# A two-layer graph network: the order of work in its last expert stage

### What is the reference?

```python
def _L1_ffn_ref(x, Wr, br, W1, b1, W2, b2, gamma, beta):
    ...
    logits = jnp.mean(x, axis=1) @ Wr + br
    routing_weights = jax.nn.softmax(logits, axis=-1)
    capacity = float(math.ceil(N * CAPACITY_FACTOR / E))
    expected_loads = routing_weights.sum(axis=0) * (N / B)
    scale = jnp.where(expected_loads > capacity, capacity / expected_loads, 1.0)
    routing_weights = jax.nn.softmax(routing_weights * scale, axis=-1)
    rw_tok = jnp.broadcast_to(routing_weights[:, None, :], (B, S, E)).reshape(N, E)
    top_w, top_i = jax.lax.top_k(rw_tok, K)          # K = 2
    top_w = jax.nn.softmax(top_w, axis=-1)
    xf = x.reshape(N, D)
    h = jax.nn.gelu(jnp.einsum('nd,edf->enf', xf, W1) + b1[:, None, :], approximate=False)
    y = jnp.einsum('enf,efd->end', h, W2) + b2[:, None, :]
    w_dense = jnp.zeros((N, E), x.dtype).at[jnp.arange(N)[:, None], top_i].add(top_w)
    out = jnp.einsum('ne,end->nd', w_dense, y).reshape(B, S, D)
    out = _layer_norm(out + x, gamma, beta)
    return out
...
x = x + _L1_ffn_ref(_layernorm(x, axis=-1)[None], ...)[0]
```

### What does the change do?

The two best experts are found from the scores of the second softmax, shifted to have the maximum one, ahead of the wait for ScalarE's exponential; the search writes the numbers directly as integers. SyncE reads the first expert's number and issues its W1 and b1 loads before it reads the second number; each expert's b1 has a semaphore of its own. ScalarE computes one throw-away Gelu before it waits for the biases. TensorE does the hidden product of chunk c + 2 between the second products of chunks c and c + 1, up to chunk 7; chunk 8 comes after the second product of chunk 7. VectorE adds beta to x ahead of each chunk and folds the four last passes over a chunk into two. The last tile takes its root from ScalarE and one Newton step. Two semaphores of an earlier stage's loads are merged into two others, with the counts to match.

```diff
-            chosen = [sp.value_load(eidx[0:1, k:k + 1], min_val=0, max_val=EX1 - 1) for k in range(2)]
-            for k, e in enumerate(chosen):
+            chosen = []
+            for k in range(2):
+                e = sp.value_load(eidx[0:1, k:k + 1], min_val=0, max_val=EX1 - 1)
+                chosen.append(e)
                 sp.dma_start(W1c[:, k], ffn1_W1[bass.ds(e, 1)]...).then_inc(sem(f"w_ffn1_in{k}"), 16)
-            w = sem("b_ffn1_in")
-            for k, e in enumerate(chosen):
                 sp.dma_start(colb[:, k * J1 // 2:(k + 1) * J1 // 2],
                              ffn1_b1[bass.ds(e, 1)].rearrange("a (j p) -> p (a j)", p=P),
-                             allow_slow_non_contiguous=True).then_inc(w, 16)
+                             allow_slow_non_contiguous=True).then_inc(sem(f"b_ffn1_in{k}"), 16)
...
-                    pool.wait_ge(sem(f"counts_in{i % LANDED}"), 16 * (i // LANDED + 1))
+                    pool.wait_ge(sem(f"panel{i % LANDED}"), panel_count(T - 1 - i % LANDED) + 16 * (i // LANDED + 1))
...
-            act.wait_ge(sem("b_ffn1_in"), 32)
+            nc.scalar.activation(top[32:33, 0:1], top[32:33, 0:1], ACT.Gelu)
...
+                    if c == 0 and j % (J1 // 2) == 0:
+                        act.wait_ge(sem(f"b_ffn1_in{j * 2 // J1}"), 16)
...
+            act.wait_ge(sem("asked"), KV_ASK + T + 4)
+            nc.scalar.sqrt(ln[:, 1, T - 1:T], ln[:, 0, T - 1:T]).then_inc(sem("answered"), 1)
...
+            def choose():
+                link(V.tensor_scalar(near_one, lg, s1, 1.0, ALU.subtract, ALU.add))
+                link(V.max(out=v8, in_=near_one))
+                V.max_index(out=eidx[0:1, 0:8].bitcast(U32), in_max=v8, in_values=near_one).then_inc(sem("routed"), 1)
+                dve.wait_ge(sem("routed"), CHOSEN)
+
-            def softmax8(k):
+            def softmax8(k, beside=None):
                 link(V.tensor_reduce(s1, lg, AX, ALU.max))
                 V.tensor_scalar(e8, lg, s1, None, ALU.subtract).then_inc(sem("asked"), 1)
+                if beside is not None:
+                    beside()
                 dve.wait_ge(sem("answered"), KV_ASK + T + k)
...
-            softmax8(2)
+            softmax8(2, choose)
             link(V.max(out=v8, in_=p8))
-            link(V.max_index(out=eidx[0:1, 8:16].bitcast(U32), in_max=v8, in_values=p8))
-            link(V.tensor_copy(top[0:1, 56:64], eidx[0:1, 8:16].bitcast(U32)))
-            V.tensor_copy(eidx[0:1, 0:8], top[0:1, 56:64]).then_inc(sem("routed"), 1)
...
+            def add_shift(c):
+                a, b = 3 * c, min(3 * c + 3, T)
+                return V.tensor_tensor(x_sb[:, a:b, :], x_sb[:, a:b, :], wB[:, 0:D].unsqueeze(1).to_broadcast([P, b - a, D]), ALU.add)
...
+                add_shift(c)
                 link(V.tensor_tensor(rows[:, a:b, :], rows[:, a:b, :],
...
+                if c == T // 3:
+                    link(V.bn_stats(stats[:, a, :], rows[:, a, :]))
+                    link(V.bn_aggr(mv[:, a, :], stats[:, a, :]))
+                    V.tensor_scalar(ln[:, 0, a:b], mv[:, a:b, 1], EPS, None, ALU.add).then_inc(sem("asked"), 1)
+                    link(V.scalar_tensor_tensor(result[:, a, :], rows[:, a, :], mv[:, a, 0:1], bcast[:, :], ALU.subtract, ALU.mult))
+                    dve.wait_ge(sem("answered"), KV_ASK + T + 4)
+                    link(V.reciprocal(ln[:, 2, a:b], ln[:, 1, a:b]))
+                    newton(ln[:, 2, a:b], ln[:, 0, a:b], ln[:, 3, a:b])
+                    V.scalar_tensor_tensor(result[:, a, :], result[:, a, :], ln[:, 2, a:b], x_sb[:, a, :], ALU.mult, ALU.add)\
+                        .then_inc(sem("out_ready"), 1)
+                    continue
...
-                    last = V.tensor_scalar(result[:, t, :], rows[:, t, :], mv[:, t, 0:1], ln[:, 2, t:t + 1],
-                                           ALU.subtract, ALU.mult)
+                    last = V.scalar_tensor_tensor(result[:, t, :], rows[:, t, :], mv[:, t, 0:1], bcast[:, :], ALU.subtract, ALU.mult)
                 link(last)
-                v = result[:, a:b, :]
-                link(V.tensor_tensor(v, v, bcast[:, :].unsqueeze(1).to_broadcast([P, b - a, D]), ALU.mult))
-                link(V.tensor_tensor(v, v, wB[:, 0:D].unsqueeze(1).to_broadcast([P, b - a, D]), ALU.add))
-                V.tensor_tensor(v, v, x_sb[:, a:b, :], ALU.add).then_inc(sem("out_ready"), 1)
+                for t in ts:
+                    last = V.scalar_tensor_tensor(result[:, t, :], result[:, t, :], ln[:, 2, t:t + 1], x_sb[:, t, :], ALU.mult, ALU.add)
+                last.then_inc(sem("out_ready"), 1)
...
+            expert_hidden(0)
+            expert_hidden(1)
+            for c in range(6):
+                expert_rows(c)
+                expert_hidden(c + 2)
+            expert_rows(6)
+            expert_rows(7)
+            expert_hidden(8)
+            expert_rows(8)
```

More of the change, by code:

```diff
@@ L297, in panel_count @@
         def panel_count(k):
-            mine = (T + 1 - k % 2) // 2
-            return 16 * (LOADS * (k // 2 + 1) if k < T else LOADS * mine + k // 2 + 1 - mine)
+            return 16 * LOADS * (k // 2 + 1)
         def prepared(j, t):
@@ L392, in load_counts @@
                 sp.dma_start(counts[:, i % LANDED, 0:(b - a) * CB * P].rearrange("p (s n) -> p s n", n=CB * P), near)\
-                    .then_inc(sem(f"counts_in{i % LANDED}"), 16)
+                    .then_inc(sem(f"panel{i % LANDED}"), 16)
             sp.wait_ge(sem("zeros_stored"), 16 * ZP)
@@ L1558, in _ @@
             link(V.tensor_tensor(lg, banks[7][0:1, 0:EX1], rowb[0:1, 512:520], ALU.add))
-            def softmax8(k):
+            near_one = top[0:1, 56:64]
+            def choose():
[4 more added lines that the diff above has]
+            def softmax8(k, beside=None):
                 link(V.tensor_reduce(s1, lg, AX, ALU.max))
                 V.tensor_scalar(e8, lg, s1, None, ALU.subtract).then_inc(sem("asked"), 1)
+                if beside is not None:
+                    beside()
                 dve.wait_ge(sem("answered"), KV_ASK + T + k)
@@ L2099, in _, with expert_hidden @@
             pe.wait_ge(sem("self_taken"), T)
-            i = 0
-            for c in range(9):
+            def expert_hidden(c):
                 n = 384 if c < 8 else P
                 for j in range(J1):
+                    i = c * J1 + j
                     if i >= 4:
@@ L2112, in _, with expert_rows @@
                     last.then_inc(sem("h1_done"), 1)
-                    i += 1
-                pe.wait_ge(sem("h1_taken"), i)
+            def expert_rows(c):
+                n = 384 if c < 8 else P
+                pe.wait_ge(sem("h1_taken"), (c + 1) * J1)
                 if c == 0:
```

### What does the profiler show before the change?

How to read it: one execution, slowest core, us unless ns; L and a number is a source line. 1 busy time by engine, 2 the same in 40 slices (tenths; PEclk the granted TensorE clock), 3 DMA queues, 4 the chain that set the end, 5 groups by cost and what they waited for, 6 DMA issues and landing times.

```text
span 2101.2 us, 32193 instructions
## 1 busy us (share of the span) xinstructions
PE 1784.4 (85%) x10457; PEld 1462.3 (70%) x10457; DVE 1227.2 (58%) x3636; ACT 817.2 (39%) x2637; POOL 1042.2 (50%) x1063
## 2 busy tenths in 40 slices
PE   3467768799989998784866999999999999987997
PEld 3442647688877877683755778887889877874765
DVE  7988759799988987775357423332212443333454
ACT  7440655689866665530434211121122311112121
POOL 0666688788877777105566333444444354440000
PEclk8569677777679999865988999999999999998999
DMA  9999942522269998914875423233333233321000
GB/s 323 364 364 361 311 81 2 127 3 2 2 167 347 349 351 231 358 31 139 237 200 96 127 89 103 79 88 99 108 109 91 76 100 101 88 67 53 16 18 21
DMA packets 271898, 308.75 MB, mean 147 GB/s; under 512 B 88092, under 2 KB 210496, under 8 KB 271739
## 3 DMA queue, kind: packets, MB, share of 16 engines
q1 hardware_dynamic: 161450, 262.05, 37.3%
q0 software_dynamic: 65504, 14.80, 8.8%
q10 hardware_dynamic: 44784, 29.93, 4.7%
HBM read 179.36 MB, written 127.34 MB: 146 GB/s over the span
## 4 chain that ended last, share of the span: by engine, by line
PE 46%; POOL 21%; DMA 11%; issue 8%; SPq 8%; DVE 6%; ACT 1%; POOLq 0%; DVEq 0%
POOL adj L537 19%; PE bank L2077 17%; DMA adj<-edgeF 8%; SPq L357 6%; PE bank L2109 4%; PE key_banks L2124 4%; PE key_banks L1933 3%; PE bank L2065 3%; PE bank L1808 3%; POOL x_sb L569 2%; PE key_banks L1985 1%; PE key_banks L1941 1%; PE key_banks L1955 1%; PE key_banks L1994 1%; PE key_banks L1948 1%
## 5 line engine op out<-in xcount | busy, mean ns | idle before, releaser
L537 POOL DMA_INDIRECT adj<-edgeF x391 | 606.9, 1552 | 239.5 <-issue 162.7
L580 POOL CAST count_ring<-xT 128x512 fp32r<-128x512 f16 (+1 forms) x525 | 306.7, 584 | 431.6 <-PE bank L2077 395.9
L2077 PE MATMUL bank<-count_ring,hparts 128*128 128x512 f32 (+2 forms) x2100 | 499.6, 382 | 0.0
L2077 PEld LDWEIGHTS bank<-count_ring,hparts 128*128 128x128 f32 x2100 | 373.8, 188 | 53.3 <-issue 3.1
L1808 PE MATMUL bank<-rows,xT 128*128 128x256 f32 x1250 | 278.8, 385 | 36.5 <-DVE xT L1186 36.3
L1808 PEld LDWEIGHTS bank<-rows,xT 128*128 128x128 f32 x1250 | 239.1, 193 | 75.9 <-DVE xT L1186 38.5
L1698 PE MATMUL key_banks<-ident,edgeF 128*128 128x128 f32 x832 | 170.4, 390 | 110.6 <-DVE accF L1019 54.5
L1698 PEld LDWEIGHTS key_banks<-ident,edgeF 128*128 128x128 f32 x832 | 160.6, 296 | 127.0 <-DVE accF L1019 68.0
L1019 DVE SCALAR_TENSOR_TENSOR accF<-key_banks,edgeF,oh 128x128 bf16<-128x128 f32 (+6 forms) x272 | 157.1, 639 | 27.4 <-ACT accF L721 19.4
L707 ACT ACTIVATE gF<-key_banks,edgeF 128x1024 bf16<-128x1024 f32 x96 | 101.7, 1110 | 72.8 <-PE bank L1718 70.9
L788 ACT ACTIVATE accF<-hT 128x128 f16<-128x128 f32 x325 | 98.2, 305 | 71.1 <-DMA hT<-adj 71.1
(11 more groups left out here) (451 smaller groups left out, 3082.1 us busy)
## 6 DMA issues: line engine op xcount, KB each, us to landing
adj<-hT SPq DMA_DIRECT2D x25, 3200.0 KB, 30.1
hT<-adj SPq DMA_DIRECT2D x26, 1600.0 KB
vals<-adj SPq DMA_DIRECT2D x24, 1600.0 KB
xT<-adj_c SPq DMA_DIRECT2D x60, 640.0 KB, 4.2
xT<-adj_c SPq DMA_DIRECT2D x45, 480.0 KB, 3.6
adj_c<-accF ACTq DMA_DIRECT2D x125, 160.0 KB
xs_d<-oh SPq DMA_DIRECT2D x14, 512.0 KB, 5.6
xT<-in_L_ffn_W SPq DMA_DIRECT2D x112, 64.0 KB
```

Of the source, the lines that this page charges most:

```text
L537: pool.indirect_dma_start(adj, bass.IndirectOffsetOnAxis(ap=idx[:, u:u + 1], axis=0), sums[:, u, :], None, compute_op=ALU.add).then_inc(se ...
L580: nc.gpsimd.tensor_copy(count_ring[:, q % SLOTS, 0:n * P].rearrange("p (s n) -> p s n", n=P), counts[:, i % LANDED, 0:n * CB * P].rearrang ...
L2077: last = mm(o[f][:, 0:seen], hparts[:, d, part * D + f * P:part * D + (f + 1) * P], count_ring[:, (T * n + d) % SLOTS, 0:seen], start=Fals ...
```

### How long did it take before?

| what | value |
|---|---|
| median of 3 runs | 2100.33 us (2099.68 to 2101.51) |
| the profiled execution's own time | 2102.91 us |
| its span in the trace | 2101.2 us |
| mean granted TensorE clock over the span | 0.884 |
| busy: TensorE, VectorE, ScalarE, GpSimd | 1784.4, 1227.2, 817.2, 1042.2 us |
| the chain's shares at lines 2109 and 2124 (the two products of the stage) | 4% each |

### What was expected?

TensorE was taken to set the pace where the change acts, until the last two chunks end on VectorE and a store. 1.6 + 5.3 + 4.0 = 10.9 us off 2100.3 gave 2089.4 us, range 2086.5 to 2093.0.

### What happened to the run time?

Run time stayed within half a per cent, down by 0.39%.

| | before | after |
|---|---|---|
| median, 6 runs each | 2102.32 us (2099.68 to 2104.06) | 2093.60 us (2091.01 to 2096.99) |
| profiled execution / its span | 2102.91 / 2101.2 us | 2093.40 / 2091.7 us |
| ratio, 95% interval | | 0.9961 [0.9948, 0.9974] |

The kernel is 0.39% faster by the ratio, which is 8.2 us; the medians lie 8.7 us apart, and the interval is 5.5 to 10.9 us. The forecast was 10.9 us off 2100.3.

A forecast was written before the change was run, and what follows sets the result against it.

The forecast's parts named there:

- The earlier choice: Ahead of the first expert weight load: softmax, two casts and one number's read leave the path; load starts 1.6 us earlier.
- The gaps: TensorE's waits for the last Gelu at eight chunks all go, filled by the next chunk's hidden product: 5.3 us.
- The end: VectorE from chunk 7's products to the last result, 15.1 us: chunk 7 saves 1.8, the last tile 2.2, together 4.0 us.
- TensorE's last products just ahead of VectorE's need: At the stage's end, TensorE's last products should end just before VectorE wants them; no separate size given.
- The way to slower: TensorE without pauses gets nine tenths of its clock; 176 us grow by 19, kernel takes 2109 us; slower: chance 0.02.
- The base: The kernel's time before the change, 2100.3 us, from which the forecast took its 10.9 us.

### Why was the prediction right in direction and wrong in size?

The forecast was 10.9 us off 2100.3, 2089.4 us, and no more than 2093.0. Measured were 2093.6 us against 2102.3, a gain of 8.7 us (5.5 to 10.9). In the traces, counted from one event ahead of the stage to the last result, the change saves 7.7 us. The main cause of the gain is VectorE's shorter end, 3.8 us of these. TensorE's new order is worth a net 2.6 and the earlier choice of the experts 1.8, and 0.45 are lost again in the first product. The main cause of the shortfall is a new wait that the order itself makes. With a third bank, which takes this wait away, the kernel took 2087.4 us.

A chunk is three tiles of 128 nodes. Chunks and tiles are counted from 0, so tile 23 is the last of chunk 7, and chunk 8 has a single tile.

**The earlier choice: right.** The forecast had the first weight load 1.6 us sooner, because two casts and the second number's read leave the path. From the common event to the first expert product it took 20.98 us instead of 22.82, 1.84 less, of which the load's own landing gave 0.16 (3.58 against 3.74). The forecast left out that the first product then takes longer. With the old order put back and all else changed, the first hidden product took 13.64 us, against 13.20 in the kernel before. In both it began at a granted clock of 0.50, and the clock reached 1.00 some 6.2 and 5.3 us later (estimates from the granted clocks of its stretches). Whether the earlier start or chance made that difference is not shown.

**The gaps: this step failed.** It said that with the next chunk's hidden product put between, all eight waits of TensorE for the last Gelu go, 5.3 us, and it put no new wait in the sum. The waits of chunks 0 to 7 did go; in the row that the forecast read, the eighth wait is chunk 8's, which stays at 0.5 us, while chunk 0's of about the same length as the others stands in another row. But nothing is put between the second products of chunks 6 and 7: behind chunk 6 no hidden product of a full chunk is left, and the new order runs the two one after the other. Until then VectorE had 20.7 us for a chunk, the time of its two products; here the next tiles come at once. VectorE's program normalises chunk 6 before it adds the tiles of chunk 7, and from its last addition of chunk 6 until it had taken tile 21 out of its bank it needed 9.7 us (2060.63 to 2070.32). Tile 23 needs that bank, because the second products go to two banks in turn. TensorE ran tiles 21 and 22 in 6.9 us, stood for 2.86, was granted a lower clock (0.69 over the tile), and took 5.42 us for tile 23 instead of 3.45. Together that is 4.8 us given back: chunk 7's second product ended at 2075.78 instead of 2060.60 + 10.36 = 2070.96.

Taking the wait away shows it. With a third bank for the second products and all else as in the change, the stretch from the first expert product to the end of chunk 7's second product fell from 174.35 to 169.46 us, and the kernel took 2087.41 us, 0.9925 [0.9911, 0.9938] of before, where the change reaches 0.9961 [0.9948, 0.9974]. With chunk 8's small hidden product moved into the pause, and two banks as in the change, the clock stayed at 1.00 and the stretch was 173.14. With TensorE's old order put back and the rest of the change kept it was 176.92, so the order as it stands is worth 2.6 us and not 5.3.

The same step also missed something on the good side. Between the old order and the new one with the third bank, all else as in the change, lie 176.92 - 169.46 = 7.5 us, not 5.3: a second product that follows its predecessor without a gap takes 10.36 us, one that starts after a wait 10.63, and that is 0.27 us at each of seven chunks. So the order brought more than was forecast and the new wait, 4.8 us, took most of it back.

How much of the 4.8 us another execution pays is open. The 2.86 us of standing follow from VectorE's work; the 2.0 us of the lower clock were seen in the one profiled execution, and elsewhere in this program a pause of 2.28 us was followed by a lower clock in one profile of six.

**The end: right, a little less.** The forecast was 4.0 us off VectorE's work from the end of chunk 7's products to the last result; it is 3.76 (15.11 to 11.35). Chunk 7's folded passes gave 1.36 us instead of 1.8, and the last tile 2.39 instead of 2.2. A folded pass with three inputs was reckoned at some 0.36 us per tile, as the passes before it (1.07 for three); three take 1.29 us, 0.43 each. ScalarE's table load for the last tile's root, 1.28 us, ran from 2079.76, ahead of the wait for it, which ended at 2085.3, as expected. VectorE's part alone, on the kernel before, shortened this end to 11.35 us as well. Its median was 1.3 us below that of the kernel before, and the interval of 0.2 to 6.3 us cannot settle the size in the whole time.

**TensorE's last products just ahead of VectorE's need: right for chunk 8, never asked for chunk 7.** Chunk 8's second product ended at 2083.52 and VectorE added it from 2084.00. The same question, put to tile 23 and its bank, would have found the wait.

**The way to slower, a lower clock in a kernel without pauses: not so.** Such a kernel was to be granted nine tenths of its clock, a figure that the author assumed and that no run shows. From 1936.5 to 2050.2 us TensorE was busy throughout, at 1.00; so it was in the kernel before from 1260 to 1523 us, also at 1.00. In the stage the clock fell where a pause had come, not where one had gone.

**The base.** The sum was taken off the median of three runs, 2100.33 us; over six it is 2102.32. Of the 4.2 us between forecast and measurement 2.0 are this and 2.2 the smaller gain. Either alone would have left the time below 2093.0, so the base, which is chance and no step of the argument, has its share in the miss. The median's gain (8.7) is 1 us more than the stage's (7.7), within its interval. The part ahead of the stage ended anywhere from 1878.8 to 1882.4 us in six profiled kernels; what sets that, and whether the merged semaphores of the earlier loads have any share in it, was not tried.

### What carries over to other kernels?

When products are reordered to close gaps on one engine, go through the new order pair by pair, the last pairs above all, and ask of each tile which buffer it needs and when the engine that empties it will have done so; a consumer with plenty of time on average can be late exactly where two of its bursts now meet (here 9.7 us of VectorE's work met 6.9 us of products). A wait that comes once in a stage is worth a buffer if one lies idle: here one free bank gave 4.8 us, more than the whole net gain of the order. Compare stages from a common event when the part ahead of them varies by more than the effect.

### What did the runs show of the hardware?

Behind a pause of 2.86 us TensorE lost 2.0 us more (5.42 us for tile 23, where a tile of the chunk before took 3.45): its granted clock, 1.00 before, was 0.97 over the first microsecond after the pause, then 0.50 for three, 0.82 over the next and 1.00 from 2075.4 on; the 0.69 over the tile is the mean of these. The row of the pause itself stands at 1.00, so the fall came after the work had restarted. The pauses of 0.66 us at each of chunks 1 to 7 in the kernel before cost no clock; it was 1.00 over all those chunks (1930 to 2081.5 us).

A pause of about this length does not always bring the fall. Some 350 us earlier every one of the six profiled kernels has a pause of 2.27 or 2.28 us, in which TensorE waits for VectorE ahead of the same product. In the changed kernel's profile the clock was 0.50 for three microseconds behind it, in the kernel before it stayed at 1.00 (for each kernel the pause first, then the rows behind it; window: us; PE, PEld, DVE, ACT and POOL busy; granted clock; DMA share; GB/s):

```profile
1714.30:1716.60 2.30, 0.03 (x1) 0.00 (x0) 2.07 (x6) 0.00 (x0) 1.91 (x4) 0.95 0.43 74
1716.60:1717.60 1.00, 1.00 (x4) 0.90 (x5) 0.00 (x0) 0.27 (x3) 0.00 (x0) 0.50 1.05 389
1717.60:1718.60 1.00, 1.00 (x4) 0.81 (x3) 0.00 (x0) 0.36 (x4) 0.00 (x0) 0.50 0.27 96
1718.60:1719.60 1.00, 1.00 (x3) 0.77 (x3) 0.00 (x0) 0.00 (x0) 0.47 (x1) 0.50 0.00 0
...
1717.40:1719.70 2.30, 0.03 (x1) 0.00 (x0) 2.08 (x6) 0.00 (x0) 1.93 (x4) 1.00 0.37 71
1719.70:1721.00 1.30, 1.29 (x7) 1.10 (x8) 0.00 (x0) 0.63 (x4) 0.00 (x0) 1.00 1.01 374
1721.00:1722.00 1.00, 1.00 (x6) 0.89 (x5) 0.00 (x0) 0.00 (x0) 0.62 (x1) 1.00 0.02 5
1722.00:1723.00 1.00, 1.00 (x6) 0.79 (x5) 0.84 (x2) 0.00 (x0) 0.00 (x0) 1.00 0.00 0
```

In the other four profiles it stayed at 1.00 too. So the length of a pause did not settle its price here, and whether every execution of the changed kernel pays the 2.0 us at tile 23 is not shown.

The start of the stage in the changed kernel shows 0.50 and 1.00 as well. TensorE was granted 0.50 from 1895 us on, a stretch in which it had little to do (0.58 us of products between 1895 and 1901.4). From the first expert product at 1901.46 it kept 0.50 until about 1907 us, 0.75 over the next microsecond, and had 1.00 from 1908 on; the first two hidden products took 23.9 us, where two at 1.00 take 20.6 (10.32 each).
